# The second norm moved from VectorE to ScalarE, and the last batch's router placed between the gate and the up products

### What is the reference?

```python
x = L0_attn_u                                   # (4, 512, 256) float32
x = x + _L0_attn_ref(_layernorm(x), ...)        # state-space mixer in chunks, gated, projected
x = x + _L0_ffn_ref(_layernorm(x), ...)         # the second norm, then two shared and eight routed experts

def _layernorm(x, axis=-1, eps=1e-05):
    m = jnp.mean(x, axis=axis, keepdims=True)
    v = jnp.var(x, axis=axis, keepdims=True)
    return (x - m) / jnp.sqrt(v + eps)

# in _L0_ffn_ref
logits = jnp.einsum('th,eh->te', xt, w_router)  # router: 8 experts, top 2
...
sgate = jax.nn.silu(jnp.einsum('th,jih->tji', xt, sg))
sup = jnp.einsum('th,jih->tji', xt, su)
out = out + jnp.einsum('tji,jhi->th', sgate * sup, sd)
```

### What was edited?

The mean is subtracted and the root divided out in another form: `xn2 = rstd2 * x + shift2` with `shift2 = -mean * rstd2`. VectorE computes `shift2` (128x1) where it computed `xn2` (128x256), and ScalarE computes `xn2` by one `Identity` with scale and bias, ahead of the copies of the tile turned in the same step. In the last batch TensorE runs the router between the first early gate product and its up product, and ScalarE copies the logits ahead of the early hidden parts. The last piece of the shared expert's weights is split in the loop's last step and not behind the loop, and `add_shared(0, 0)` changes places with `score()`. The diff, without its declarations of a tile and a semaphore:

```diff
@@ -458,6 +460,7 @@
                 pool.wait_ge(mv2_ready, n + 1)
                 pool.tensor_tensor(var2[:], mv2[:, 1:2], eps[:, 0:1], ALU.add).then_inc(var2_ready, 1)
                 pool.wait_ge(var2_ready, n + 1)
+                pool.wait_ge(xn2_ready, n)
                 pool.tensor_tensor(rstd2[:], var2[:], power[:, 0:1], ALU.pow).then_inc(rstd2_ready, 1)
 
             def mixer(b, more):
@@ -615,6 +618,14 @@
                     act.wait_ge(attn_ps, n - 1)
                 act.activation(ygh[:, c % 2], XTB[:], ACT.Copy).then_inc(ygh_ready, 1)
 
+            def second_norm(b, c):
+                n = b * CH + c
+                act.wait_ge(shift2_ready, n + 1)
+                if not isinstance(n, int) or n > 1:
+                    act.wait_ge(x2t_ps, n - 1)
+                act.wait_ge(xn2_saved[c % 2], 16 * (b * (CH // 2) + c // 2))
+                act.activation(xn2[:, c % 2, :], res[:, tile(n), :].rearrange("p o d -> p (o d)"), ACT.Identity, bias=shift2[:], scale=rstd2[:]).then_inc(xn2_ready, 1)
+
             def second_turned(b, c):
                 n = b * CH + c
                 act.wait_ge(x2t_ps, n + 1)
@@ -646,7 +657,10 @@
 
             def mixer(b, more):
                 for c in range(CH if more else CH + 3):
-                    one, three_, nxt = behind(b, c, 1), behind(b, c, 3), ahead(b, c, more)
+                    one, two, three_, nxt = behind(b, c, 1), behind(b, c, 2), behind(b, c, 3), ahead(b, c, more)
+                    if c == CH + 2:
+                        act.wait_ge(attn_ps, TILES)
+                        split_shared(0, PIECES - 1)
                     if more and c == 3:
                         front_cs_high(b + 1)
                         front_sums(b + 1)
@@ -654,6 +668,7 @@
                         front_exps(b + 1)
                         square(*one)
                         decays(*nxt, 0)
+                        second_norm(*two)
                         if three_:
                             second_turned(*three_)
                         decays(*nxt, 1)
@@ -665,16 +680,15 @@
                             decays(*nxt, 0)
                             decays(*nxt, 1)
                             products(*nxt)
+                        if two:
+                            second_norm(*two)
                         if three_:
                             second_turned(*three_)
-                    if not more:
-                        for i in EARLY.get(c, ()):
-                            hidden(0, 0, i, True)
-                        if c < PIECES - 1:
-                            if c == 0:
-                                act.wait_ge(stage_loaded[0], 16)
-                                act.wait_ge(z_ps, CH * BATCH)
-                            split_shared(0, c)
+                    if not more and c < PIECES - 1:
+                        if c == 0:
+                            act.wait_ge(stage_loaded[0], 16)
+                            act.wait_ge(z_ps, CH * BATCH)
+                        split_shared(0, c)
                     if more and c == 0:
                         front_turned(b + 1)
                     if more and c == 1:
@@ -695,6 +709,9 @@
                         front_z(b + 1, 3)
                     if three_:
                         router_logits(*three_)
+                    if not more:
+                        for i in EARLY.get(c, ()):
+                            hidden(0, 0, i, True)
                     if more and c == 1:
                         front_feature(b + 1, 2)
 
@@ -747,10 +764,6 @@
                     for m in parts[i] if i < len(parts) else ():
                         part_high_of(m // 4, m % 4)
 
-            act.wait_ge(attn_ps, TILES)
-            act.wait_ge(x1_ready, TILES)
-            act.wait_ge(z_ps, CH * BATCH)
-            split_shared(0, PIECES - 1)
             for i in range(2):
                 act.wait_ge(xn2_saved[i], 16 * TILES // 2)
             act.wait_ge(route_step, 1)
@@ -967,10 +980,8 @@
                 n = b * CH + c
                 dve.wait_ge(mv2_ready, n + 1)
                 dve.wait_ge(rstd2_ready, n + 1)
-                if not isinstance(n, int) or n > 1:
-                    dve.wait_ge(x2t_ps, n - 1)
-                dve.wait_ge(xn2_saved[c % 2], 16 * (b * (CH // 2) + c // 2))
-                dve.tensor_scalar(xn2[:, c % 2, :], res[:, tile(n), :], mv2[:, 0:1], rstd2[:], ALU.subtract, ALU.mult).then_inc(xn2_ready, 1)
+                dve.wait_ge(xn2_ready, n)
+                dve.scalar_tensor_tensor(shift2[:], mv2[:, 0:1], -1.0, rstd2[:], ALU.mult, ALU.mult).then_inc(shift2_ready, 1)
 
             def second_low(b, c):
                 n = b * CH + c
@@ -996,6 +1007,8 @@
             def mixer(b, more):
                 for c in range(CH if more else CH + 3):
                     one, two, three_, nxt = behind(b, c, 1), behind(b, c, 2), behind(b, c, 3), ahead(b, c, more)
+                    if c == CH + 2:
+                        split_low(0, PIECES - 1)
                     if more and c == 0:
                         front_norm(b + 1)
                     if 0 < c < CH:
@@ -1216,14 +1229,13 @@
                 dve.wait_ge(part_high, 4 * j + i + 1)
                 dve.tensor_tensor(low, raw, high.bitcast(F32), ALU.subtract).then_inc(part_low, 1)
 
-            split_low(0, PIECES - 1)
             for i in range(2):
                 dve.wait_ge(xn2_saved[i], 16 * TILES // 2)
             limit_logits()
 
             gated(0, 1, 0)
+            add_shared(0, 0)
             score()
-            add_shared(0, 0)
             compare(0, 5)
             gated(0, 1, 1)
             compare(5, 10)
@@ -1490,7 +1502,7 @@
                     last = pe.matmul(POST[:, 0:NE], x2f[:, k, :], router_s[:, k, :], start=k == 0, stop=k == KT - 1)
                 last.then_inc(lg_ps, 1)
 
-            def gate_up(par, q, i):
+            def gate_up(par, q, i, parts=(0, 1)):
 
                 n = (par * CH + q) * IT + i
                 toks = bass.ds(q * SEQ, SEQ)
@@ -1501,7 +1513,8 @@
                 elif isinstance(n, int) and n == 1:
                     pe.wait_ge(exp_done, 2 * TILES)
                     pe.wait_ge(gb_ready, TILES)
-                for g, done, freed in ((0, gate_ps, gate_ready), (1, up_ps, prod_ready)):
+                for g in parts:
+                    done, freed = ((gate_ps, gate_ready), (up_ps, prod_ready))[g]
                     pe.wait_ge(freed, n - 1 if i >= 2 else (par * CH + q) * IT)
                     if isinstance(q, int) and q == 0:
                         pe.wait_ge(wl_ready, PIECES * par + min((i + 1) // 2 + 1, PIECES - 1))
@@ -1542,8 +1555,8 @@
                         front_z(b + 1, 2)
                         front_z(b + 1, 3)
                     if not more:
-                        for i in EARLY.get(c, ()):
-                            gate_up(0, 0, i)
+                        for i in EARLY.get(c, ())[:1]:
+                            gate_up(0, 0, i, (0,))
                     if more and c == 0:
                         front_turn(b + 1)
                     if more and c == 1:
@@ -1553,6 +1566,11 @@
                         front_feature(b + 1, 3)
                     if three_:
                         router_logits(*three_)
+                    if not more:
+                        for i in EARLY.get(c, ())[:1]:
+                            gate_up(0, 0, i, (1,))
+                        for i in EARLY.get(c, ())[1:]:
+                            gate_up(0, 0, i)
                     if more and c == 1:
                         front_feature(b + 1, 1)
                         front_feature(b + 1, 2)
```

More of the change, by code:

```diff
@@ L145, in program @@
         rstd2 = mb("rstd2", [P, 1])
+        shift2 = mb("shift2", [P, 1])
         xn2 = mb("xn2", [P, 2, DM])
@@ L239, in program @@
         w_z_loaded, wz_split = sem("w_z_loaded"), sem("wz_split")
+        shift2_ready = sem("shift2_ready")
         cell_ready, table_ready, csh_ready, seg_step = (sem(n) for n in ("cell_ready", "table_ready", "csh_ready", "seg_step"))
```

### What does the profiler show before the change?

How to read it: one execution, slowest core, us unless ns; L and a number is a source line. 1 busy time by engine, 2 the same in 40 slices (tenths; PEclk the granted TensorE clock), 3 DMA queues, 4 the chain that set the end, 5 groups by cost and what they waited for, 6 DMA issues and landing times.

```text
span 682.5 us, 12677 instructions
## 1 busy us (share of the span) xinstructions
PE 631.8 (93%) x3888; PEld 548.8 (80%) x3889; DVE 417.4 (61%) x844; ACT 328.7 (48%) x693; POOL 227.0 (33%) x243
## 2 busy tenths in 40 slices
PE   7878989998999888999899999889999999999992
PEld 7657878877877766978788888779999999999992
DVE  4867788888877863777768656644344334334440
ACT  4754673684495444223556536444344444443441
POOL 2015146235416520003771100234254353435431
PEclk8989999999999999999899999989999999999997
DMA  7020000000000003501387885522734546643321
GB/s 242 1 102 14 9 10 17 8 9 11 14 1 16 15 17 113 246 0 59 117 343 296 313 311 176 170 32 46 261 50 133 186 94 215 190 132 54 46 26 21
DMA packets 23108, 70.24 MB, mean 103 GB/s; under 512 B 4032, under 2 KB 15296, under 8 KB 21280
## 3 DMA queue, kind: packets, MB, share of 16 engines
q1 hardware_dynamic: 14560, 59.53, 23.1%
q0 software_dynamic: 8512, 10.26, 9.3%
HBM read 44.54 MB, written 25.24 MB: 102 GB/s over the span
## 4 chain that ended last, share of the span: by engine, by line
PE 58%; DVE 9%; ACT 4%; issue 3%; DMA 2%; POOLq 0%; DVEq 0%; POOL 0%; ACTq 0%
PE bank L1332 16%; PE bank L1334 16%; PE bank L1333 16%; PE bank L1685 3%; DMA whole<-experts_dram 2%; DVE gate L987 2%; PE bank L1450 2%; DVE ring L1217 2%; ACT hh L642 1%; PE bank L1659 1%; DVE hl L989 1%; PE bank L1433 1%; PE bank L1441 1%; DVE res L1094 1%; PE bank L1425 1%
## 5 line engine op out<-in xcount | busy, mean ns | idle before, releaser
L517 POOL DMA_INDIRECT out_dram<-ry,slot_rows x39 | 61.8, 1584 | 110.3 <-ACT ry L791 76.6
L1332 PE MATMUL bank<-ring,xsh 128*128 x234 | 87.3, 373 | 3.1 <-DVE xsl L1277 2.8
L1334 PE MATMUL bank<-ring,xsl 128*128 x234 | 83.7, 358 | 0.0
L1333 PE MATMUL bank<-ring,xsh 128*128 x234 | 83.4, 357 | 0.0
L775 ACT ACTIVATE rg<-bank 128x256 f32<-128x256 f32 (+1 forms) x117 | 40.8, 349 | 80.8 <-PE bank L1334 79.2
L1291 DVE TENSOR_TENSOR rh<-rg,bank 128x256 f32<-128x256 f32 (+1 forms) x117 | 44.0, 376 | 56.3 <-ACT rg L775 56.3
L507 POOL DMA_INDIRECT pair<-xn_d,slot_token x39 | 38.2, 980 | 102.7 <-PE bank L1659 70.5
L1281 DVE TENSOR_TENSOR rhl<-bank,rhh 128x512 fp32r<-128x512 f32 x39 | 26.9, 690 | 62.3 <-ACT rhh L780 62.3
L1332 PE MATMUL bank<-x2h,ring 128*128 128x512 f32 (+1 forms) x160 | 64.1, 400 | 0.0
L1333 PE MATMUL bank<-x2l,ring 128*128 128x512 f32 (+1 forms) x160 | 63.1, 394 | 0.0
L1334 PE MATMUL bank<-x2h,ring 128*128 128x512 f32 (+1 forms) x160 | 62.9, 393 | 0.0
(11 more groups left out here) (253 smaller groups left out, 1696.5 us busy)
## 6 DMA issues: line engine op xcount, KB each, us to landing
whole<-experts_dram SPq DMA_DIRECT2D x8, 1920.0 KB, 9.1
split_d<-ring SPq DMA_DIRECT2D x16, 960.0 KB, 6.1
ring<-split_d SPq DMA_DIRECT2D x4, 3840.0 KB, 12.2
ahead_of<-experts_dram SPq DMA_DIRECT2D x2, 1920.0 KB, 11.2
xn_d<-xn SPq DMA_DIRECT2D x16, 128.0 KB, 1.7
out_dram<-res SPq DMA_DIRECT2D x4, 512.0 KB, 9.0
res<-u_dram SPq DMA_DIRECT2D x1, 1536.0 KB, 9.4
w_in_s<-w_in_dram SPq DMA_DIRECT2D x1, 776.0 KB, 6.7
```

The source lines that it names most:

```text
L517: pool.indirect_dma_start(out_d, bass.IndirectOffsetOnAxis(ap=slot_rows[:, n:n + 1], axis=0), ry[:, n % 2, :], None, bounds_check=(TILES + ...
L1332: pe.matmul(out, ah, bh, start=start, stop=False)
L1333: pe.matmul(out, ah, bl, start=False, stop=False)
L1334: return pe.matmul(out, al, bh, start=False, stop=stop)
```

### How fast was the old version?

| what | value |
|---|---|
| time, median of 3 runs | 681.53 us (679.88 to 681.79) |
| the profiled execution: its own time | 684.24 us |
| the profiled execution: span of the profile | 682.5 us |
| granted TensorE clock, mean of the span | 0.982 |
| PE busy | 631.8 us (93%) |
| DVE busy | 417.4 us (61%) |
| ACT busy | 328.7 us (48%) |
| POOL busy | 227.0 us (33%) |

### What happened to the run time?

The kernel now needs 3.8% more time.

The changed kernel took 707.92 us (median of 4 runs, 704.9 to 712.13) beside 681.5 us before; the ratio is 1.0383, 95% interval 1.0342 to 1.0423. That is 26.4 us slower, where 9 us slower was forecast. The profiled execution took 704.9 us, and its span is 20.7 us longer than that of before (703.2 beside 682.5 us). Lines of the page, changed kernel: the span, busy times of three engines, and the granted TensorE clock in 40 slices.

A forecast was written before the change was run, and what follows sets the result against it. TensorE, VectorE and ScalarE were taken as one chain between batches, TensorE setting the pace from the shared expert on. 681.5 + 14.7 - 2.4 - 3.0 = 690.8 us; forecast 690.5, between 684.5 and 696.5.

The forecast's parts named there:

- the sum: Whole kernel: 681.5 us before, plus 14.7 for three turns, minus 2.4 on VectorE, minus 3.0 at the mixer's end, 690.8 us.
- The turn, forecast at 4.9 us, three times: Fourth step of the first three batches: ScalarE's norm waits for the shift, delaying everything behind by 4.9 us, 14.7 in all.
- VectorE's gain, forecast at 2.4 us: VectorE hands over the 0.41 us norm, keeping a 128x1 multiplication: about 0.2 us saved in some twelve of sixteen tiles.
- The tail, forecast at 3.0 us of gain: Mixer's end: moved router and logits remove 3.9 us of waits for logits; counted as 3 us because the router awaits copies.

### Why was the prediction wrong?

The direction and the main mechanism were right, and the sum missed: 690.5 us with 684.5 to 696.5 was forecast and 707.92 us measured. The steps that failed are above all the two gains, of 2.4 us on VectorE and 3.0 us behind the mixer's last logits: neither came, and losses of 2.5 and 2.1 us stood in their place. The third is the cost of the turns from one batch to the next, which was right in kind and too small, 17.4 us in place of 14.7. With 1.4 us that the rest of the kernel gave back, these make, up to rounding, the 20.7 us by which the profiled executions differ, where the sum had 9.3.

**The main cause.** In the fourth step of the first three batches ScalarE runs the norm ahead of the copies of the turned tile, and there VectorE issues the shift only behind six taps of 4.03 us. ScalarE stood idle 5.06, 4.73 and 4.79 us there, and with it slid the copies, the load of a table, four Silus and gb, for which TensorE and VectorE then waited: the three turns hold 17.4 of the 20.7 us. With the norm put behind these in that one step, all else as changed, the kernel took 690.36 us, 17.6 us less than the 707.92 us of the change, 1.0117 of the kernel before in place of 1.0383; with the norm alone moved to ScalarE and the changes to the last batch's router and to the last split left out, it took 705.55 us, 1.0277 of the kernel before.

**The turn, forecast at 4.9 us, three times: right, but too small in all.** The wait itself had the forecast size: with TensorE kept busy in its gaps by small products that nothing reads, and the clock at 1.00, the second and third turn were 4.95 and 4.78 us longer than before. Left idle, TensorE also lost its clock: in the changed kernel the granted clock fell to half in parts of all three turns, and they were 5.43, 5.42 and 6.54 us longer, 17.4 in place of 14.7 us. The step put the clock at nothing: TensorE came back from its waits at half of it. The Trainium skill, "TensorE: Matmul & The Clock Gate", Part 1, says that "the default state is throttled, and activity releases the throttle"; the trace agrees: in the first turn the clock fell to half after 2.78 us without work, 0.58 us of the router's products and the start of a second wait, and it was at 1.00 again after TensorE had been busy throughout.

**VectorE's gain, forecast at 2.4 us: none.** Its operation did shrink, from 0.41 to 0.15 us. But in nine steps the sum of y, next to it in VectorE's list, waits for TensorE all the same, 6.3 us in all where it waited 6.1, and the first turn began at 93.28 us where it began at 93.27. What came instead is a loss in the mixer's other steps, 2.5 us: also there the norm stands ahead of the copies that the router needs, and outside the turns TensorE waited 6.7 us for them up to the tail, where it had waited 2.7. With the norm behind the copies in every step the other steps took 119.1 us in place of 120.7, before the change 118.2. The norm is also longer on ScalarE than it was on VectorE. Its line in the changed kernel (durations in ns, least, median and most; then what it waited for):

```profile
L627 ACT ACTIVATE xn<-res,shift,rstd x16: 589/596/602, 74.2 to 280.9; 128x256 f32<-128x256 f32 x16
its engine sat idle before it (us, times) until:
  DVE shift L984: 25.5, 8
```

It takes 0.60 us, where the copies of a tile of the same size take 0.37, and ScalarE stood idle ahead of it for 25.5 us in eight of sixteen steps. The Trainium skill, "ScalarE: Activation LUTs", section "What ACT_TABLE_LOAD costs", puts 93 ns on each scale or bias that is read per partition, and 186 ns plus 0.833 ns an element on the rest; as an estimate that gives 0.59 us for this norm, and the trace agrees with 0.596.

**The tail, forecast at 3.0 us of gain: a loss of 2.1.** The tail goes from the sum of y in the last batch's fourth step to the first operation on all the logits. Two errors. Of the 3.9 us of waits for logits that I put at the mixer's end, only 2.6 lie there; the other 1.3 lie in earlier batches. And the wait that went was taken over by the next: TensorE, past the router earlier, waited for x1 3.8 us in the tail where it had waited 1.3 (and 1.3 more at the same line for nothing that the profile shows), and 4.6 us for the copies that stand behind the norm. With the norm behind the copies everywhere that last wait was 1.7 us and the tail 28.04 us, 1.6 us shorter than before. With the norm left on VectorE and only the router, the logits and the last split moved, TensorE waited the same 3.8 and 1.7 us, 5.5 in place of the 5.2 us before the change, and the kernel took 684.28 us beside 683.5, no difference: the waits for logits went, and as much waiting came behind them.

**What stays open.** The profiled execution is 20.7 us longer by its span, the median 26.4 us. The changed kernel's four executions took 704.9, 705.39, 710.45 and 712.13 us at a mean clock of 0.969, 0.969, 0.962 and 0.958, so the longer ones ran at the lower clock; where it fell in those that have no trace isn't shown.

### What carries over to other kernels?

An operation moved to another engine takes a place in that engine's list, and all that stands behind it there waits for whatever the operation waits for. So look, step by step, where its input is made, not only at its length: here one step in four, where other work stood ahead of the input, held most of the loss, and the output wasn't needed before the next step. A wait of a few microseconds on TensorE has a second price when the clock falls in it, and a wait that is removed is worth only what lies up to the next one.

### What did the runs show of the hardware that was not expected?

The clock fell although neither wait of a turn was long, 2.78 and 2.27 us in the first, and it fell early in the second of them: TensorE had stood 2.78 us, run the router's four small products in 0.58 us, and stood again for less than half a microsecond; the clock was 0.81 from 96.0 to 96.5 us and 0.50 from 96.5 to 97.0. It fell at the same place in the other two turns. Keeping TensorE busy with small products in the gaps kept the clock at 1.00 through the three turns in one run, and in two of three in another. A float32 product of 128x64 went as two matmuls of 0.11 us each.
